# Front stage and expert routing reordered: residuals and bias accumulated on TensorE, norm statistics read from PSUM, routing constants loaded once

### What is the reference?

```python
x = L0_attn_x                                  # 2 x 1024 tokens, 128 features, float32
x = x + 0.5 * _L0_ffn_ref(_layernorm(x), ...)  # quantized linear map with bias
x = x + _L0_attn_ref(_layernorm(x), ...)       # causal, 16 heads, tanh clamp
x = x + 0.5 * _L0_ffn_ref(_layernorm(x), ...)
x = x + 0.5 * _L1_ffn_ref(_layernorm(x), ...)  # 16 experts, each takes its top 256 tokens
x = x + _L1_attn_ref(_layernorm(x), ...)
x = x + 0.5 * _L1_ffn_ref(_layernorm(x), ...)

def _L0_ffn_ref(x, weight, bias, delta_w, delta_act):
    x_q = mxfp4_pseudo_quant(x, delta_act)     # blocks of 32, scale by a power of two, round to FP4 values
    w_q = mxfp4_pseudo_quant(weight, delta_w.reshape(-1, 1))
    return jnp.einsum('bsd,od->bso', x_q, w_q) + bias
...
    scores = jax.nn.softmax(flat_x @ gate_w.T, axis=-1).T      # in _L1_ffn_ref
    topk_weight, topk_idx = jax.lax.top_k(scores, C)           # C = 256
```

### What does the change do?

- The residual x and half the bias enter the PSUM bank of the map as two extra matmuls (x by the identity, a row of ones by the bias), so VectorE's update and GpSimd's sum of x and bias go. In the attention's output projection x is added in the same way.
- VectorE takes the norm statistics straight from PSUM; ScalarE copies the new x out of PSUM.
- The weights are quantized ahead of the first statistics; the halving goes into the weights; the start waits for three small transfers and not five.
- TensorE's order in f1 and f2 is changed: in f1 all four quarters are mapped before the projections of the attention, in f2 the logits come after the last maps. VectorE normalises one quarter more.
- The expert stages' eight constants are loaded once, in the front stage. The search loop is unrolled in the program, and the ranking after it uses one matmul round trip and fewer operations. The scores that TensorE turns are written ahead of those that go to memory.

```diff
 class QuantFfn:
...
-    def update(self, dve, k):
-        dve.wait_ge(self.mapped, k + 1)
-        dve.wait_ge(self.added, k // 2 + 1)
-        dve.scalar_tensor_tensor(out=g.X[:, of, :].rearrange("p t d -> p (t d)"), in0=g.ps[6 + k % 2], scalar=0.5,
-                                 in1=g.XB[:, of, :].rearrange("p t d -> p (t d)"), op0=ALU.mult, op1=ALU.add
-                                 ).then_inc(self.updated, 1)
+    def begin_map(self, pe, k):
+        if k >= 2:
+            pe.wait_ge(self.updated, k - 1)
+        pe.matmul(g.ps[6 + k % 2], g.ident[:, :], self.flat(k), start=True, stop=False, skip_group_check=True)
+        pe.matmul(g.ps[6 + k % 2], g.ones[0:1, :], g.bias4[0:1, :], start=False, stop=False, skip_group_check=True)
...
+    def update(self, act, k):
+        act.wait_ge(self.mapped, k + 1)
+        act.wait_ge(self.next.stats, 4 * k + 4)
+        act.activation(self.flat(k), self.g.ps[6 + k % 2], ACT.Copy).then_inc(self.updated, 1)
+
+    def next_stats(self, dve, k):
+        dve.wait_ge(self.mapped, k + 1)
+        norm_stats(dve, self.g, self.next, k, self.g.ps[6 + k % 2])
...
-                pool.wait_ge(y.x0, 16)
-                with_bias(f1, 0)
-                pool.wait_ge(y.x1, 16)
-                with_bias(f1, 1)
...
-                for b in range(2):
-                    pool.wait_ge(z.added, b + 1)
-                    with_bias(f2, b)
...
-                act.wait_ge(y.small, 80)
+                act.wait_ge(y.small, 48)
...
+                weights()
                 dve.wait_ge(y.x0, 16)
                 for k in range(2):
                     norm_stats(dve, g, f1.norm, k)
-                weights()
...
+                    if first == 0:
+                        for j in range(2):
+                            pe.matmul(OUT[b][:, j * BANK:(j + 1) * BANK], g.ident[:, :], f2.flat(2 * b + j), start=True,
+                                      stop=False, skip_group_check=True)
                     for p in range(first, end):
...
-                residual(0)
                 dve.wait_ge(z.multiplied, 2 * NU * PAIRS)
-                for k in range(2):
-                    norm_stats(dve, g, f2.norm, k)
...
+                summed_stats(0)
+                for k in range(2):
+                    norm_inverse(dve, g, f2.norm, k)
+                dve.wait_ge(z.added, 2)
+                norm_apply_vector(dve, g, f2.norm, 1, g.XN)
...
+                pe.wait_ge(z.added, 2)
+                for k in range(2):
+                    f2.begin_map(pe, k)
                 for k in range(2):
                     f2.turn(pe, k)
                 for k in range(2):
                     f2.map(pe, k)
-                for k in range(2):
-                    f2.turn_next(pe, k)
+                pe.wait_ge(z.added, 4)
+                for k in (2, 3):
+                    f2.begin_map(pe, k)
+                for k in (2, 3):
+                    f2.turn(pe, k)
+                for k in (2, 3):
+                    f2.map(pe, k)
+                for k in range(2):
+                    f2.next_turn(pe, k)
                 for k in range(2):
                     logits(k)
...
 def stage_experts(nc, g, sem, n, final, prepared):
...
-                sp.dma_start(same[:, :], c["c_same"]).then_inc(z.loaded, 16)
...
-                sp.dma_start(SD[:, :, :], c["c_Sd"]).then_inc(z.loaded, 16)
...
-                with dve.Fori(0, SEARCH_STEPS) as i:
+                for i in range(SEARCH_STEPS):
...
-                ch(dve.tensor_scalar(gt[:, :], S2[:, :], thr, 0.0, ALU.is_gt, ALU.add, accum_out=cnt[:, 0:1]))
-                ch(dve.tensor_scalar(eq[:, :], S2[:, :], thr, None, ALU.is_equal))
-                ch(dve.tensor_tensor_scan(pre[:, :], eq[:, :], zeros[:, :], 0.0, ALU.add, ALU.add))
-                dve.tensor_copy(cnt2[:, :], pre[:, CW - 1:CW]).then_inc(z.onehot, 1)
...
+                dve.tensor_tensor_scan(pre[:, :], gt[:, :], zeros[:, :], 0.0, ALU.add, ALU.add).then_inc(z.onehot, 1)
+                ch(dve.tensor_tensor_scan(pre_eq[:, :], eq[:, :], zeros[:, :], 0.0, ALU.add, ALU.add))
...
-                pe.wait_ge(z.loaded, 128)
                 pe.wait_ge(z.permuted, 1)
```

More of the change, by code:

```diff
@@ L59, with __init__, wait_normed, norm_stats @@
 class NormSems:
-    def __init__(self, sem, name):
-        (self.stats, self.moments, self.dev, self.rdev, self.shift, self.normed, self.normed_last, self.turned,
+    def __init__(self, sem, name, by_vector=()):
+        (self.stats, self.moments, self.dev, self.rdev, self.shift, self.normed, self.normed_v, self.turned,
          self.xt) = (sem(name + "_" + x) for x in (
-             "stats moments dev rdev shift normed normed_last turned xt").split())
+             "stats moments dev rdev shift normed normed_v turned xt").split())
+        self.by_vector = by_vector
+    def wait_normed(self, eng, k, count=4):
+        mine = [q for q in range(k + 1) if (q in self.by_vector) == (k in self.by_vector)]
+        eng.wait_ge(self.normed_v if k in self.by_vector else self.normed, 4 * len(mine) - 4 + count)
 def quarter(k):
     return range(4 * k, 4 * k + 4)
-def norm_stats(dve, g, s, k):
+def norm_stats(dve, g, s, k, source=None):
     for t in quarter(k):
-        dve.bn_stats(g.stats[:, t, :], g.X[:, t, :]).then_inc(s.stats, 1)
+        of = g.X[:, t, :] if source is None else source[:, (t % 4) * D:(t % 4 + 1) * D]
+        dve.bn_stats(g.stats[:, t, :], of).then_inc(s.stats, 1)
     for t in quarter(k):
@@ L104, in norm_apply, with norm_apply_vector @@
                        scale=g.rdev[:, t:t + 1]).then_inc(s.normed, 1)
-def norm_apply_last(dve, g, s, out):
-    for t in quarter(3):
+def norm_apply_vector(dve, g, s, k, out):
+    for t in quarter(k):
         dve.tensor_scalar(out[:, t, 0:D], g.X[:, t, :], g.moments[:, t, 0:1], g.rdev[:, t:t + 1],
-                          ALU.subtract, ALU.mult).then_inc(s.normed_last, 1)
+                          ALU.subtract, ALU.mult).then_inc(s.normed_v, 1)
 def norm_turn(pe, g, s, k, src, into):
[L116 to L121, removed]
+    for j, t in enumerate(quarter(k)):
+        s.wait_normed(pe, k, j + 1)
+        pe.transpose(into[:, j * P:(j + 1) * P], src[:, t, 0:D], g.ident[:, :]).then_inc(s.turned, 1)
 def norm_keep(act, g, s, k, turned):
@@ L204, with __init__, flat @@
 class QuantFfn:
[L207 to L211, removed]
+    def __init__(self, g, sem, name, after, norm_by_vector, next_banks):
+        self.g, self.after, self.next_banks = g, after, next_banks
+        self.norm, self.next = NormSems(sem, name + "n", norm_by_vector), NormSems(sem, name + "o", (3,))
+        (self.chained, self.quanted, self.turned, self.yt, self.mapped, self.updated) = (
+            sem(name + "_" + x) for x in "chained quanted turned yt mapped updated".split())
         self.chain = None
+    def flat(self, k):
+        return self.g.X[:, 4 * k:4 * k + 4, :].rearrange("p t d -> p (t d)")
     def quant(self, dve, h, phase):
@@ L262, in map, with next_apply_vector, next_turn, next_keep @@
             at = k * BANK + j * P
-            mm = pe.matmul(g.ps[6 + k % 2][:, j * D:(j + 1) * D], g.XT[:, at:at + P], g.WQT[:, :], start=True, stop=True)
+            mm = pe.matmul(g.ps[6 + k % 2][:, j * D:(j + 1) * D], g.XT[:, at:at + P], g.WQT[:, :], start=False, stop=True,
+                           skip_group_check=True)
         mm.then_inc(self.mapped, 1)
[L266 to L297, removed]
+    def update(self, act, k):
[5 more added lines that the diff above has]
+        norm_stats(dve, self.g, self.next, k, self.g.ps[6 + k % 2])
+    def next_apply_vector(self, dve, k):
+        dve.wait_ge(self.updated, k + 1)
+        norm_apply_vector(dve, self.g, self.next, k, self.after)
+    def next_turn(self, pe, k):
+        if k >= 2:
+            pe.wait_ge(self.next.xt, k - 1)
+        norm_turn(pe, self.g, self.next, k, self.after, self.g.ps[self.next_banks + k % 2])
+    def next_keep(self, act, k):
+        norm_keep(act, self.g, self.next, k, self.g.ps[self.next_banks + k % 2])
 E1 = 16
@@ L336, in stage_front @@
 def stage_front(nc, g, sem):
-    f1, f2 = QuantFfn(g, sem, "ffn0", g.XN), QuantFfn(g, sem, "ffn1", g.XNS)
+    f1, f2 = QuantFfn(g, sem, "ffn0", g.XN, (), 4), QuantFfn(g, sem, "ffn1", g.XNS, (1,), 0)
     y = Shared()
-    (y.small, y.x0, y.x1, y.gate, y.factors, y.bias, y.chained, y.wq, y.turned, y.wqt, y.logits) = (
-        sem("st_" + x) for x in "small x0 x1 gate factors bias chained wq turned wqt logits".split())
+    (y.small, y.ident, y.x0, y.x1, y.consts, y.factors, y.bias, y.chained, y.wq, y.turned, y.wqt, y.logits, y.table) = (
+        sem("st_" + x) for x in "small ident x0 x1 consts factors bias chained wq turned wqt logits table".split())
     z = Shared()
@@ L469, in _ @@
                 sp.dma_start(W[:, :, :], w_dram[0].rearrange("d (k f) -> d k f", k=3)).then_inc(z.w, 16)
-                sp.dma_start(g.gate[:, :], g.i["c_gate"]).then_inc(y.gate, 16)
```

(124 more changed lines are left out.)

140 lines of the change are left out of this document (61 added, 79 removed).

### Where does the old version spend its time?

One profiled execution on the slowest core, in us unless ns is written; L12 is line 12 of the kernel. 1 busy time (PEld: TensorE's weight loads), 2 busy tenths in 40 slices (PEclk: granted clock), 3 DMA queues, 4 the chain that ended last, 5 costly groups with the idle time before them and its releaser, 6 DMA issues. The chain is left out here.

```text
span 1381.0 us, 18918 instructions
## 1 busy us (share of the span) xinstructions
PE 1150.9 (83%) x6221; PEld 573.6 (42%) x6221; DVE 864.0 (63%) x1895; ACT 692.1 (50%) x847; POOL 523.8 (38%) x517
## 2 busy tenths in 40 slices
PE   1599999999999846579836899999999998576885
PEld 0344444444444842369721222222222222335774
DVE  7456576666766656623357888888888880674231
ACT  3477777777777142012230366666666666221221
POOL 1056566665657102268600121221231121024774
PEclk9799999999999957789965799999999999697997
DMA  1000010101010106047568202211210000412662
GB/s 58 1 6 23 21 33 22 31 22 36 22 31 18 32 3 206 14 106 185 99 140 188 38 1 47 47 19 28 47 35 13 1 1 5 148 31 49 155 156 47
DMA packets 58385, 74.71 MB, mean 54 GB/s; under 512 B 21942, under 2 KB 46646, under 8 KB 56502
## 3 DMA queue, kind: packets, MB, share of 16 engines
q1 hardware_dynamic: 44028, 64.68, 18.1%
q0 software_dynamic: 11264, 8.92, 4.5%
q10 hardware_dynamic: 3024, 0.22, 0.2%
HBM read 60.51 MB, written 12.98 MB: 53 GB/s over the span
## 5 line engine op out<-in xcount | busy, mean ns | idle before, releaser
L1600 DVE TENSOR_REDUCE at_MX<-psum 128x1 f32<-128x512 f32 x512 | 318.1, 682 | 60.7 <-PE psum L1677 60.6
L1571 ACT ACTIVATE at_PR<-psum 128x1024 f32<-128x1024 f32 x256 | 251.5, 1022 | 178.7 <-PE psum L1692 178.6
L1677 PE MATMUL psum<-at_KS,at_QS 120*128 120x512 bf16 x512 | 205.8, 404 | 7.7 <-DMA at_KS<-at_parts_dram 6.7
L1543 POOL TENSOR_TENSOR at_PR<-at_PR,at_FAC 128x512 f32<-128x512 f32 x64 | 81.0, 1266 | 345.4 <-ACT at_PR L1571 345.4
L1692 PE MATMUL psum<-at_QS,at_KS 122*128 122x512 bf16 x512 | 192.3, 386 | 5.1 <-DMA at_QS<-at_MR 4.6
L522 ACT ACTIVATE PR<-psum 128x1024 f32<-128x1024 f32 x144 | 140.9, 1026 | 84.7 <-PE psum L761 79.7
L761 PE MATMUL psum<-Q,K 64*128 64x512 f32 (+3 forms) x768 | 145.3, 508 | 3.1 <-ACT PR L522 3.1
L527 ACT ACTIVATE PR<-PR 128x1024 f32<-128x1024 f32 x144 | 144.5, 1062 | 0.0
L1708 PE MATMUL psum<-at_PR,at_VG 128*32 128x512 f32 x1024 | 136.2, 604 | 9.5 <-ACT at_OTS L1565 4.7
L773 PE MATMUL psum<-PR,V 128*64 128x512 f32 (+3 forms) x768 | 139.7, 495 | 0.1
L1324 PE MATMUL psum<-moe_XGT,moe_WE 128*128 128x256 f32 x512 | 124.9, 400 | 7.1 <-ACT moe_XGT L1085 6.8
(11 more groups left out here) (220 smaller groups left out, 1526.2 us busy)
## 6 DMA issues: line engine op xcount, KB each, us to landing
moe_WE<-in_c_We SPq DMA_DIRECT2D x32, 768.0 KB, 4.3
XB<-at_r_dram SPq DMA_DIRECT2D x32, 256.0 KB, 3.9
at_QS<-at_parts_dram SPq DMA_DIRECT2D x24, 192.0 KB
at_KS<-in_c_krows SPq DMA_DIRECT2D x8, 384.0 KB
at_parts_dram<-at_SPL SPq DMA_DIRECT2D x12, 256.0 KB, 2.5
moe_rows_dram<-XNS SPq DMA_DIRECT2D x2, 1152.0 KB, 10.1
at_KS<-at_parts_dram SPq DMA_DIRECT2D x16, 128.0 KB
at_QS<-at_MR SPq DMA_DIRECT2D x128, 1.0 KB
```

The costliest lines, as they stand in the source:

```text
L1543: pool.tensor_tensor(pr, pr, FAC[:, 4 * (s // 2):4 * (s // 2) + 4, :], ALU.mult).then_inc(z.factored, 1)
L1571: act.activation(PR[:, gu % PRS, 2 * r:2 * r + 2, :].rearrange("p h n -> p (h n)"), g.psum[:, 2 * r * BANK:(2 * r + 2) * BANK], ACT.Exp).t ...
L1600: dve.tensor_reduce(MX[:, 4 * (r // 2 % 4) + r // 8, r % 2:r % 2 + 1], bank(("max", c))[:, :], AX, ALU.max).then_inc(z.reduced, 1)
L1677: pe.matmul(bank(("max", c))[:, :], QS[0:MROW, t, h, I * P:(I + 1) * P], KS[0:MROW, t, h, khalf * BANK:(khalf + 1) * BANK], start=True, st ...
```

### How fast was the old version?

| what | before |
|---|---|
| median of 3 runs | 1372.04 us (1371.27 to 1375.13) |
| the profiled execution's own time | 1382.75 us |
| span of its profile | 1381.0 us |
| mean granted TensorE clock | 0.912 |
| PE busy | 1150.9 us (83%) |
| DVE busy | 864.0 us (63%) |
| ACT busy | 692.1 us (50%) |
| POOL busy | 523.8 us (38%) |

### What was predicted before the run?

Dependent chains on VectorE, ScalarE and TensorE at stage borders, with little overlap, were taken as the bound. Gains 4.5 + 2.5 + 4 + 6 + 3 + 1 = 21 us, somewhat less for joints: 1353 us, range 1344 to 1363.

### Faster or slower?

Run time went down by 2.3%.

The change took the median from 1371.65 to 1340.3 us (four runs each; the first three of before had 1372.04; 1334.83 to 1347.04 after it): a ratio of 0.9773, 95% interval 0.9748 to 0.9799, so 31 us less.

The account below looks back on a forecast made before the run.

Parts of the forecast that it names:

- the search loop: Expert stages: unrolling removes most of the 0.25 us before each step and some register handling; 3 us a stage, 6 for two.
- the ranking: Expert stages: one matmul round trip and a dependent 0.69 us scan with small operations go; 1.4 us a stage, 3 for two.
- The constants: First expert stage: TensorE waited 8.33 us, last for these loads; about 4 us of it go.
- writing the turned scores first: Expert stages: this order of writes gives 0.4 us each, entered as 1 us in the sum.
- Start to the first clamp: Front stage: less VectorE and GpSimd work, some cost back from reordering; the clamp, at 66.28 us before, starts 4 to 5 us earlier.
- The weights' step: Front stage: a weight-quantization step on 128x4 elements falls from 2.26 us to about 0.2 once GpSimd's bias work is gone.
- the losing side: f1 and f2: 20 added 512-column matmuls cost twice as much at half clock, outweighing the gains: 1380 us; slower given 0.03.
- The second map: Added matmuls delay the turn about 2 us; mapping the second half before the logits returns 4 to 5; net 2 to 3.

### Why was the prediction wrong?

The direction was right; the size was not. 21 us were forecast with a range down to 1344 us, and 31 were measured, 1340.3 us. Three things were too small in the forecast or missing from it: the search loop (6 us forecast, 10.9 measured), the ranking (3 forecast, 4.2 measured) and a gain of 2.7 us at the start of the attention that was in no term. With the new front stage and the expert stages of before the kernel took 1360.2 us, 11 us less than before (10.4 by the medians of the runs beside it); the expert stages, that is their routing and its constants, give the other 20, and by the intervals of the two ratios this split is good to some 4 us. The main cause of the gain is the shorter chain of dependent steps on VectorE in the routing, above all the unrolled search loop: with the loop alone put back the kernel took 1349.1 us, 8.8 us more.

- **The search loop, the term that was mis-sized most.** The prediction read one step of the first stage, 0.25 us of idle time, and counted 3 us a stage. It missed that an instruction whose operand address comes from the loop counter also starts 0.10 us later (0.31 us after the one it waits for, unrolled 0.21), and that the second stage need not behave like the first. Measured: 14 steps took 35.4 and 37.8 us before, 31.0 and 31.3 after, 10.9 us in all and not 6. The loop gives about 10 of these, 14 steps of 0.30 us and 14 of 0.41; the rest is a single step of the second stage, which waited 1.24 us for TensorE's count before and 0.40 after, and in another unrolled kernel 1.64.
- **The ranking after the search.** 1.4 us a stage were forecast; from the last step to the list positions it went from 6.7 to 4.6 us, 2.1 us in each stage. Besides the scan of 0.69 us, a sum of 0.42 us and four operations on one column of 0.16 us each are gone from the rows there, with a wait for TensorE. No run puts the ranking back alone.
- **The constants.** About 4 us were forecast in the first stage, and 1 us in two stages for writing the turned scores first. From the start of the first stage to the copy of the turned scores it went from 6.6 to 3.8 us, 2.8 us for both together there. With the constants loaded in the stages again the kernel took 1344.3 us, 4.0 us more, with overlapping intervals; TensorE idled 7.81 us until the last of them came, 4.51 without them, so they cost 3.3 us. The order of the scores gave 0.4 us a stage, as forecast. Right in kind and a little less than forecast.
- **Start to the first clamp.** 4 to 5 us were forecast. Against the 66.0 us of before it was 2.0 us in the profile after, 3.5 with the new front stage and the old expert stages, 5.2 with the loop put back and 10.1 with the constants loaded again; the mean of the four is 5.2. The weights' step fell from 2.26 to 0.17 us, as forecast. The four added matmuls on the path took 8 us at 1.2 GHz in one execution and 4.2 at 2.4 GHz in another, 2.0 or 1.05 each. The prediction took 0.9 us each, where the row that it names, eight records or four matmuls in 5.26 us, gives 1.3, and kept half the clock for the losing side. The cost did come up, but the stage won all the same.
- **A gain that was in no term.** The attention's first rows ran at half the clock before (granted clock 0.50, now 1.00): twelve records of score matmuls in 3.78 us, now 2.00, and four of projections in 2.87, now 1.99. From the clamp to the column sums of the last pair of heads the attention takes 369.7 us and not 372.4. The likely reason is that TensorE idled 3.11 us right before these rows and now 0.91 to 1.20. That is argued, not shown; four matmuls put into the old kernel's idle time at 20.6 us left the time unchanged (ratio 0.9999).
- **The second map.** 2 to 3 us were forecast. From the last scaling to the expert stage it took 54.2 us before and 50.0 to 51.4 in four profiles with the new front stage, 2.8 to 4.3 us less; the identity matmuls that add the residual cost 0.9 us ahead of it. That leaves 1.9 to 3.4 us, near the forecast. The steps fit too: the first turn comes 18.1 to 18.8 us after the last scaling and not 17.2, where a delay of 2 us was forecast, and the turn of the second half 34.1 to 34.4 us and not 38.5, where 4 to 5 us were to come back.

Not all of the 31 us is located. The two profiles that these numbers come from differ by 24.5 us, since the one after the change is of an execution 6.7 us slower than the median. It is also the one with the latest clamp of the four with this front stage, and the clock before the clamp is worth up to 8 us; so the rest is likely the clock, but no execution near the median of the full change was profiled. The two profiles of before show no such spread: the clamp came at 66.28 and 66.01 us.

Summed by rows, new front stage alone against the full change: loops 12.0, ranking 4.1, constants and order of the scores in the first stage 3.5, order in the second 0.4: 20.0 us, where the medians differ by 19.9. So close a match is partly luck: the spans of these two profiles differ by 14.1 us, as the execution of the full change lost 3 us up to the first expert stage and as much again behind its routing. That the loops count 12.0 here and 8.8 when the loop alone is put back comes mostly from its turn in the second stage, 2.72 us a step in one kernel and 2.50 in the other, 3.1 us over 14 steps.

The Trainium skill, page "TensorE: Matmul & The Clock Gate", section "Part 1: The HAM clock gate", says that TensorE runs at either 1.2 or 2.4 GHz and that the number of slow matmuls at the start of one kernel varies between its runs. The profiles here agree: the granted clock between 40 and 60 us was 0.67 after the full change and 1.00 with the constants loaded again, with the same code in that stretch but for loads that SyncE issues.

The profiles first compared differ by 35.7 us, more than the medians do: 11.88 us of idle time at one expert stood in the first profile of before and in no other.

### What carries over to other kernels?

In a chain of short dependent instructions, a loop in the program is priced per turn by the distance from the last instruction of one turn to the first of the next, plus what each instruction on the path adds whose operand is addressed by the loop counter; read it in every stage that runs the loop, since here it went from 0.40 to 0.60 us for the same body. Before a gap in one profile is explained, or the rows of two profiles are added up to a difference of medians, compare each profiled execution's own time with its median: here the one before was 11 us above it and the one after 6.7. Work added to TensorE in a stage where it starts and stops is to be priced at both clocks, with the likelier one in the sum.

### What was not expected of the hardware?

- Executions of the same front code, but for the loads of constants, reached the first clamp at 55.94, 60.81, 62.47 and 63.98 us, by the clock that TensorE was granted from 33 us on (0.51 between 33.4 and 41.4 us in the last, 1.00 in the first). The timed runs after the change spread over 12 us, those of before over 5 to 7.
- The same loop body took 2.50, 2.62 and 2.72 us a step in the second expert stage of three kernels, and 2.51 to 2.52 in the first stage of all; unrolled it took 2.21 to 2.22 us in both, but for a few steps that waited for TensorE's count (one of 3.65 us).
- With GpSimd adding the bias (4.63 us for two sums of 128x1024), a VectorE instruction on 128x4 elements took 2.26 us; without it 0.17. No run leaves out that sum alone, so this is read from the two kernels' rows only.
